# Attention and whitening on one core: a new order of steps, four of eight key blocks in two halves, and a sum kept by DMA

## The chip, the cores and the metric

The kernel runs on one core of a Trainium2 chip. The metric is the device time of one execution in microseconds (us); lower is better. A core has TensorE (PE; PEld is its weight load), VectorE (DVE), ScalarE (ACT), GpSimd (POOL), SyncE (SP, which here only issues DMAs) and 16 DMA engines.

## The reference

For 16 images of 64x64 pixels with 256 channels, a non-local attention block and then a whitening over all pixels, in float32:

```python
theta = x @ w_theta                              # (B, 4096, 32)
phi   = maxpool2x2(x @ w_phi)                    # (B, 1024, 32)
g     = maxpool2x2(x @ w_g)                      # (B, 1024, 128)
attn  = softmax(theta @ phi.T)                   # (B, 4096, 1024)
y     = sigma * (attn @ g) @ w_out + x           # (B, 4096, 256)
f     = y - mean(y)                              # over all 65536 pixels
ff    = (1 - 1e-3) * f @ f.T / (n - 1) + 1e-3 * eye(256)
out   = solve_triangular(cholesky(ff), f) * gamma + beta
```

## The kernel before

The program has an opening (projections of the first image), one long stream over all 16 images, the covariance and its inverse root, and a last stage that reads y back and whitens it. The change concerns the stream and, in the opening, one copy.

In the stream a tile is 512 query pixels, so an image has 8 tiles; 1024 keys are 8 blocks of 128. A **step** q is one key block b of one tile t (q = 8t + b), and an image has 64 steps. Each engine runs its own Python loop over all steps; what an engine does at a step, and in which order, is written there, and semaphores tie the engines together. At step q:

- PE computes `scores_t(q+5)` (L488, keys by queries, into one of two halves of `ps_st`; it waits until ACT has read block q+3), at b = 2 and 4 `project_out` of the tile before (L525 to L527), then `attend(q)`, e times g, summed over the eight blocks in `ps_oy`. Where the block is split (here b = 3 and 7), attend is three matmuls of fp32r halves (L504, L505, L507), otherwise one float32 matmul that the profile shows as two rows of L511. Then PE works on the **item** of the step, if it has one.
- Items use the two halves of `ps_scores` in turn, so an item waits until the one before the last is read. A *chunk* (even steps, L451) gives the scores of 128 queries against all keys, nine chunks ahead of their tile: DVE takes the row maximum (`maximum`, L689), and ACT sums the exponentials (`exp_sum`, L588). A *project* (`PROJ_STEPS`, eight in an image) projects a tile of the next image: theta and phi (L416 to L421), then g (L429 to L431). *moments* (L273, L274) adds y times y, *turn_g* (L438) transposes g.
- ACT exponentiates block q+5 (`exponentiate`, L596); at b = 0 it rounds the tile's output (`split_o`, L602); it also rounds x (`split_x`, L557, two steps after a project), theta (L562) and phi (`stack_phi`, L572 and twice L575).
- DVE has, besides the maximum, `o_lo` (`split_o`, L706, b = 0), the residual (L730, b = 3 and 5, into `y_val`), `weight_scale` (L713, L715, b = 2), the rounding of y (`split_y`, L738), max-pools (L652, L660), lower halves of theta and phi (L668, L674), `split_g` (L681, L683) and `add_moments` (L696).
- POOL makes e_hi and e_lo of the split blocks three steps ahead (`split_e`, L804, L806), the lower halves of x and y (L796, L819), and adds y into a running sum (`sum_y`, L814).
- SP loads x, stores y, and at b = 6 turns the maxima of the tile after next into a row of theta (`turn_max`, L355, four small DMAs), which `scores_t` needs.

```python
def is_split(q): return q % 4 == 3
pe.matmul(acc, g_hi[:, u, b, :], e_hi[:, e_slot, :], start=first, stop=False)   # L504, a split block
pe.matmul(acc, g_val[:, u, b, :], e_val[:, q % RING, :], start=first, stop=last)  # L511, any other
```

Of the kernel before, what the change touches and what calls it, by code (L numbers as in the profile page):

```python
# [19 lines left out]
def attention_whitening_kernel(nc, xT, xN, w_theta, w_phi, w_g, w_out, sigma, gamma, beta, outT):  # L20
# [32 lines left out]
    SPLIT_AHEAD = 3  # L53
# [5 lines left out]
    MOMENT_STEPS = (13, 29, 45, 57)  # L59
    TURN_STEP = 51  # L60
    Y_RING = 4
# [6 lines left out]
    with ExitStack() as ctx:  # L68
# [39 lines left out]
        phi_pool = sb("phi_pool", [P, 2, P])  # L108
        phi_hi = sb("phi_hi", [P, 2, P], F32R)
# [6 lines left out]
        scale = sb("scale", [P, 2, NC])  # L116
# [16 lines left out]
        s_const0 = sem("s_const0")  # L133
        s_const = sem("s_const")
# [27 lines left out]
        s_phi = isem("s_phi")  # L162
# [8 lines left out]
        s_elo = isem("s_elo")  # L171
        s_av = isem("s_av")
# [4 lines left out]
        s_scale = isem("s_scale")  # L177
# [3 lines left out]
        s_ysum = isem("s_ysum")  # L181
# [8 lines left out]
        with nc.Block() as block:  # L190
# [29 lines left out]
            def _(dve):  # L220
# [6 lines left out]
                dve.wait_ge(s_setup_dma, 16 * SETUP_LOADS)  # L227
                tp = [(w_t[:, :, :], slice(k * DA, (k + 1) * DA)) for k in range(3)]
# [26 lines left out]
        def is_split(q):  # L255

            return q % 4 == 3

        def splits(q):
            return sum(is_split(k) for k in range(q))  # L260

# [30 lines left out]
        def stream(img, opening=False, closing=False):  # L292
# [22 lines left out]

            def half_of(kind, k):
                return ps_scores[:, place_of[kind, k] % 2, :]
# [9 lines left out]
            with nc.Block() as block:  # L327
                @block.sync
                def _(sp):
# [27 lines left out]

                    load_xt(2)
                    load_xt(3)
                    if opening:  # L360
                        for k in range(4, TILES + 2):
                            load_xt(k)
                        for t in range(2):
                            turn_max(t)
                        for t in range(2):
                            sp.wait_ge(s_row[t], 16 * NC)
                        return
                    for t in range(3):
                        load_xn(t)
                    for q in range(last_q):  # L370
                        t, b = divmod(q, MB)
                        _n, kind, k = at_step.get(q - 4, (None, None, None))
                        if kind == "project" and k + 4 < loads:
                            load_xt(k + 4)
                        if b == 5 and t >= 1:
# [3 lines left out]
                        if b == 6 and t + 2 < rows:  # L379
                            turn_max(t + 2)  # L380
# [8 lines left out]
                    for k in range(2):  # L389
                        sp.wait_ge(s_row[k], 16 * NC * len(range(2 + k, rows, 2)))  # L390

                @block.tensor
                def _(pe):
# [47 lines left out]
                    def scores(acc, k):  # L441
# [3 lines left out]
                        if c_in == 0:  # L445
                            done = TILES * (1 if opening else image)
                            pe.wait_ge(s_phi, 2 * done)
# [44 lines left out]
                    def attend(q):  # L492
# [8 lines left out]
                        if is_split(q):  # L501
                            e_slot = splits(q) % SPLIT_RING
                            pe.wait_ge(s_ehi, splits(q + 1))
                            pe.matmul(acc, g_hi[:, u, b, :], e_hi[:, e_slot, :], start=first, stop=False)  # L504
                            pe.matmul(acc, g_lo[:, u, b, :], e_hi[:, e_slot, :], start=False, stop=False)  # L505
                            pe.wait_ge(s_elo, splits(q + 1))
# [32 lines left out]
                    for q in range(last_q):  # L539
# [3 lines left out]
                        if b in (2, 4) and t >= 1:  # L543
                            project_out(t - 1, b // 4)
# [8 lines left out]
                def _(act):  # L553
# [11 lines left out]
                    def stack_phi(k):  # L565
# [4 lines left out]
                        if k >= 2:  # L570
                            act.wait_ge(s_philo, k - 1)
# [25 lines left out]

                    def split_o(t):
# [5 lines left out]
                    if opening:  # L604
                        for k in range(TILES + 1):
# [3 lines left out]
                            if k >= 2:  # L609
                                stack_phi(k - 2)  # L610
                        stack_phi(TILES - 1)
# [4 lines left out]
                    for q in range(AHEAD):  # L616
                        exponentiate(q)
                    for q in range(last_q):
# [6 lines left out]
                        for before in (1, 2, 3):  # L625
                            _n, kind, k = at_step.get(q - before, (None, None, None))
                            if kind == "chunk" and before == 1:
                                exp_sum(k)
                            elif kind == "turn_g" and before == 1:
                                copy_g(k)  # L630
                            elif kind == "project" and before == 1:
                                theta_hi(k)
                            elif kind == "project" and before == 2 and k + 2 < loads:
                                split_x(k + 2)
                            elif kind == "project" and before == 3:
                                stack_phi(k)

                @block.vector
                def _(dve):
# [7 lines left out]
                    def pool_phi(k):  # L647
# [4 lines left out]
                        dve.tensor_reduce(pooled(phi_pool[SHIFT:, k % 2, :]),  # L652
# [18 lines left out]
                    def phi_lo(k):  # L671
                        buf, place = which(k)
                        dve.wait_ge(s_phihi, k + 1)
                        dve.tensor_tensor(phi[2 * DA:3 * DA, buf, place * P:(place + 1) * P],  # L674
                                          phi_pool[SHIFT:, k % 2, :],
                                          phi_hi[SHIFT:, k % 2, :].bitcast(F32), ALU.subtract).then_inc(s_philo, 1)

                    def split_g(k):
                        buf = which(k * TILES)[0]
                        dve.wait_ge(s_gval, k + 1)  # L680
                        dve.tensor_copy(g_hi[:, buf, :, :], g_val[:, buf, :, :]).then_inc(s_ghi, 1)  # L681
                        dve.wait_ge(s_ghi, k + 1)
# [15 lines left out]

                    def round_o(t):
# [9 lines left out]
                    def weight_scale(t):  # L709
# [4 lines left out]
                        dve.wait_ge(s_recip, t + 1)  # L714
# [690 lines left out]
```

## Time and profile before

| what | us |
|---|---|
| median of 3 runs (2712.25 to 2713.77) | 2712.88 |
| the profiled execution's own time | 2711.1 |
| its span, from the first to the last instruction | 2709.4 |
| PE, DVE, ACT, POOL busy | 2553.2, 1920.3, 1756.6, 1471.1 |

The profile shows one execution. In a timeline a row is an instruction or several of one form in turn: start, duration, engine, line, operation, output and inputs, shape, and in brackets how long the engine sat idle before it and what released it. PE rows overlap, since matmuls are pipelined: the pace is read from one start to the next. In a view of windows each engine has its busy time and number of instructions. The stream runs from 67.7 to about 2249 us. The 16 DMA engines are busy for 30% of it.

### The profile page before, as it was taken

To read this page: it belongs to the slowest core of one execution; us is meant where nothing else is said; L and a number is where in the kernel's file an instruction comes from. 1 tells how busy PE (TensorE), PEld (TensorE's weight loads), DVE (VectorE), ACT (ScalarE), POOL (GpSimd) and SP (SyncE) were. 2 spreads that over 40 slices of the span, in tenths; PEclk is the share of its full clock that TensorE was granted. 3 is DMA by queue.
4 is the path that set the end of the run, shared out by engine and by line. 5 is a ranking of instruction groups with operands and counts; after the bars stand their busy time and mean duration, and the time that the engine had idled before them with its cause. 6 is when DMAs were issued, how large, how long until landed. Compare 5 with 4: busy or idle time off the path is not lost. (4 is left out here: it accounts for less than half of the span.)

```text
span 2709.4 us, 35436 instructions
## 1 busy us (share of the span) xinstructions
PE 2553.2 (94%) x10883; PEld 1837.4 (68%) x10883; DVE 1920.3 (71%) x2505; ACT 1756.6 (65%) x3091; POOL 1471.1 (54%) x1032
## 2 busy tenths in 40 slices
PE   5999999999999999999999999999999995899998
PEld 3666666666666666666666666666666663688887
DVE  7677777777777777777777777777777653566665
ACT  5667676767666676767667677676767660355555
POOL 3566666666666666666666666666656661111111
PEclk8999999999999999999999999999999996899999
DMA  2323233332323232323232323232322223699995
GB/s 83 109 86 96 91 94 94 90 98 75 110 73 103 84 102 86 102 86 102 86 102 86 102 79 108 79 97 83 101 78 79 78 71 140 220 358 355 356 356 216
DMA packets 167875, 338.18 MB, mean 125 GB/s; under 512 B 85280, under 2 KB 85664, under 8 KB 167712
## 3 DMA queue, kind: packets, MB, share of 16 engines
q1 hardware_dynamic: 149280, 269.09, 32.0%
q0 software_dynamic: 18432, 67.12, 6.1%
q8 instruction: 77, 1.26, 0.2%
q14 instruction: 86, 0.70, 0.1%
HBM read 201.66 MB, written 134.22 MB: 124 GB/s over the span
## 5 line engine op out<-in xcount | busy, mean ns | idle before, releaser
L588 ACT ACTIVATE dump<-ps_scores,neg_max 128x1024 bf16<-128x1024 f32 x512 | 570.2, 1114 | 402.0 <-DVE neg_max L689 399.3
L511 PE MATMUL ps_oy<-e_val,g_val 128*128 128x512 f32 x1536 | 786.1, 593 | 0.0
L596 ACT ACTIVATE e_val<-ps_st 128x512 f32<-128x512 f32 x1024 | 589.5, 597 | 261.3 <-PE ps_st L488 257.2
L689 DVE TENSOR_REDUCE neg_max<-ps_scores 128x1 fp32r<-128x1024 f32 x512 | 623.8, 1219 | 64.7 <-PE ps_scores L451 61.8
L451 PE MATMUL ps_scores<-phi,theta 96*128 96x512 f32 x1024 | 526.9, 596 | 6.2 <-ACT dump L588 6.2
L488 PE MATMUL ps_st<-theta,phi 97*128 97x512 f32 x1024 | 450.2, 440 | 52.8 <-ACT e_val L596 48.8
L796 POOL TENSOR_TENSOR x_lo<-x_raw,x_hi 128x1024 fp32r<-128x1024 f32 x126 | 300.2, 2383 | 318.0 <-ACT x_hi L557 318.0
L819 POOL TENSOR_TENSOR y_split<-y_val,y_split 128x1024 fp32r<-128x1024 f32 x127 | 304.3, 2396 | 224.1 <-DVE y_split L738 224.1
L451 PEld LDWEIGHTS ps_scores<-phi,theta 96*128 96x128 f32 x1024 | 195.7, 192 | 253.4 <-issue 234.6
L806 POOL TENSOR_TENSOR e_lo<-e_val,e_hi 128x512 fp32r<-128x512 f32 x256 | 341.4, 1333 | 20.5
L488 PEld LDWEIGHTS ps_st<-theta,phi 97*128 97x128 f32 x1024 | 192.5, 188 | 180.1 <-ACT e_val L596 116.8
L804 POOL CAST e_hi<-e_val 128x512 fp32r<-128x512 f32 x256 | 159.0, 621 | 279.6 <-ACT e_val L596 279.6
L814 POOL TENSOR_TENSOR y_sum<-y_sum,y_val 128x1024 f32<-128x1024 f32 x128 | 308.0, 2406 | 1.2 <-DVE y_val L730 1.2
L511 PEld LDWEIGHTS ps_oy<-e_val,g_val 128*128 128x128 f32 x1536 | 274.3, 190 | 49.6 <-ACT e_val L596 8.2
L730 DVE SCALAR_TENSOR_TENSOR y_val<-ps_oy,scale,x_nat 128x256 f32<-128x256 f32 x512 | 223.8, 479 | 49.5 <-PE ps_oy L527 41.5
L706 DVE TENSOR_TENSOR o_lo<-ps_oy,o_hi 128x512 fp32r<-128x512 f32 x128 | 88.5, 692 | 235.7 <-ACT o_hi L602 235.6
L1355 DVE TENSOR_TENSOR x_lo<-ps_scores,x_hi 128x1024 fp32r<-128x1024 f32 x128 | 156.8, 1225 | 138.1 <-ACT x_hi L1331 138.1
L273 PE MATMUL ps_scores<-y_split 128*128 128x512 f32 x520 | 229.0, 440 | 22.7 <-ACT dump L588 16.6
L274 PE MATMUL ps_scores<-y_split 128*128 128x384 f32 x520 | 176.7, 340 | 0.0
L1331 ACT CAST x_hi<-ps_scores 128x1024 fp32r<-128x1024 f32 x128 | 130.0, 1015 | 53.0 <-PE ps_scores L1295 50.1
L1284 POOL DMA_DIRECT2D out<-y_val x64 | 34.2, 534 | 237.0 <-DVE y_val L1362 231.9
L525 PE MATMUL ps_oy<-w_o_hi,o_hi 128*128 128x256 f32 x512 | 145.3, 284 | 14.4 <-DVE y_val L730 12.9
(174 smaller groups left out, 4671.5 us busy)
## 6 DMA issues: line engine op xcount, KB each, us to landing
x_raw<-in_xT SPq DMA_DIRECT2D x128, 512.0 KB, 3.6
x_nat<-in_xN SPq DMA_DIRECT2D x128, 512.0 KB, 5.6
y_spill<-y_val SPq DMA_DIRECT2D x127, 512.0 KB, 2.9
theta<-y_spill SPq DMA_DIRECT2D x64, 512.0 KB, 6.3
y_split<-y_spill SPq DMA_DIRECT2D x64, 512.0 KB, 6.4
out<-y_val POOLq DMA_DIRECT2D x64, 512.0 KB, 6.1
out<-x_nat POOLq DMA_DIRECT2D x64, 512.0 KB, 6.1
theta<-neg_max SPq DMA_DIRECT2D x512, 0.5 KB, 3.2
```

The lines of the kernel that those rows point to most:

```text
L273: pe.matmul(acc[:, 0:NT], y2[:, 0:P], y2, **flags)
L451: last = pe.matmul(acc[:, h * NT:(h + 1) * NT], theta[0:SHIFT, image % 2, c_in * P:(c_in + 1) * P], phi[0:SHIFT, image % 2, h * NT:(h + 1) ...
L488: pe.matmul(ps_st[:, q % 2, :], phi[0:SHIFT + 1, u, b * P:(b + 1) * P], theta[0:SHIFT + 1, u, place * NT:(place + 1) * NT], start=True, st ...
L511: pe.matmul(acc, g_val[:, u, b, :], e_val[:, q % RING, :], start=first, stop=last).then_inc(s_av, 1)
L588: act.activation(dump[:, k % 2, :], half_of("chunk", k), ACT.Exp, bias=neg_max[:, t % TURNS, j:j + 1].bitcast(F32), accum_out=total[:, t % ...
L596: act.activation(e_val[:, q % RING, :], ps_st[:, q % 2, :], ACT.Exp).then_inc(s_e, 1)
L689: dve.tensor_reduce(neg_max[:, t % TURNS, j:j + 1], half_of("chunk", k), AX.X, ALU.max, negate=True).then_inc(s_max, 1)
L730: last = dve.scalar_tensor_tensor(y_val[:, t % 3, j, :], out, scale[:, t % 2, j:j + 1], x_nat[:, t % 3, j, :], ALU.mult, ALU.add)
L796: pool.tensor_tensor(x_lo[:, k % 2, :, :], x_raw[:, k % 2, :, :], x_hi[:, k % 2, :, :].bitcast(F32), ALU.subtract).then_inc(s_xlo, 1)
L806: pool.tensor_tensor(e_lo[:, splits(q) % SPLIT_RING, :], e_val[:, q % RING, :], e_hi[:, splits(q) % SPLIT_RING, :].bitcast(F32), ALU.subtr ...
L814: pool.tensor_tensor(y_sum[:, :, :], y_sum[:, :, :], y_val[:, t % 3, :, :], ALU.add).then_inc(s_ysum, 1)
L819: pool.tensor_tensor(y_split[:, t % Y_RING, :, C:], y_val[:, t % 3, :, :], y_split[:, t % Y_RING, :, 0:C].bitcast(F32), ALU.subtract).then ...
```

## The change

Blocks b = 1, 4, 6, 7 of each tile are split (before 3 and 7). Rounding e to e_hi is done by POOL for 1, 4 and 7 and by ACT for 6 (`round_e`); the rest e_lo by DVE for 1 and 4 (`rest_e`) and by POOL for 6 and 7. Steps of rounding x and phi are tables of their own, the moments' steps move, and the order within a step changes on each engine. Of a project PE does the g part one step later. The second copy of phi is a DMA from SP in place of ACT's (`second_phi`). The factor sigma goes into w_out once, so that `scale` falls away. The sum of y is an accumulating DMA from POOL's queue. `split_g` becomes two pieces at steps 55 and 59. SP turns the maxima first in step b = 7.

```diff
-    MOMENT_STEPS = (13, 29, 45, 57)
+    MOMENT_STEPS = (15, 29, 43, 59)
+    XHI_STEPS = (4, 10, 13, 19, 28, 29, 34, 42)
...
+    SPLIT = (1, 4, 6, 7)
+    REST_ON_VECTOR = (1, 4)
+    HALF_ON_SCALAR = (6,)
...
+                dve.tensor_scalar(w_o[:, :], w_o[:, :], sig[:, 0:1], None, ALU.mult).then_inc(s_wscaled, 1)
...
-            return q % 4 == 3
+            return q % MB in SPLIT
...
+                    def second_phi(k):
+                        sp.wait_ge(s_phihi, k + 1)
+                        sp.dma_start(phi[DA:2 * DA, buf, cols].bitcast(F32),
+                                     phi[0:DA, buf, cols].bitcast(F32)).then_inc(s_phi2[buf], 16)
...
                     for q in range(last_q):
                         t, b = divmod(q, MB)
+                        if b == 7 and t + 2 < rows:
+                            turn_max(t + 2)
...
-                        if b == 5 and t >= 1:
+                        if b == 7 and t >= 1:
                             store_y(t - 1)
...
                         attend(q)
+                        if due(q - 1, "project") is not None:
+                            item_rest(at_step[q - 1][0])
                         if q in at_step and q > 0:
                             item(at_step[q][0])
-                            item_rest(at_step[q][0])
+                            if at_step[q][1] == "moments":
+                                item_rest(at_step[q][0])
...
-                        act.copy(phi_hi[SHIFT:, k % 2, :], phi_pool[SHIFT:, k % 2, :]).then_inc(s_phihi, 1)
-                        act.wait_ge(s_phihi, k + 1)
-                        for m in range(2):
-                            act.copy(phi[m * DA:(m + 1) * DA, buf, cols],
-                                     phi_hi[SHIFT:, k % 2, :].bitcast(F32)).then_inc(s_phi, 1)
+                        act.copy(phi[0:DA, buf, cols], phi_pool[:, k % 2, :]).then_inc(s_phihi, 1)
...
+                        act.copy(e_hi[:, splits(q) % SPLIT_RING, :], e_val[:, q % RING, :]).then_inc(s_ehi_act, 1)
...
+                        dve.tensor_tensor(e_lo[:, slot, :], e_val[:, q % RING, :], e_hi[:, slot, :].bitcast(F32),
+                                          ALU.subtract).then_inc(s_elo_dve, 1)
...
-                        dve.wait_ge(s_recip, t + 1)
-                        dve.tensor_scalar(scale[:, t % 2, :], recip[:, t % 2, :], sig[:, 0:1], None,
-                                          ALU.mult).then_inc(s_scale, 1)
...
+                        k = due(q - 1 - 1, "project")
+                        if k is not None:
+                            pool_g(k)
+                        if q + REST_AHEAD < last_q and is_split(q + REST_AHEAD):
+                            rest_e(q + REST_AHEAD)
...
-                            pool.wait_ge(s_ysum, t)
-                        pool.tensor_tensor(y_sum[:, :, :], y_sum[:, :, :], y_val[:, t % 3, :, :],
-                                           ALU.add).then_inc(s_ysum, 1)
+                            pool.wait_ge(s_ysum, 16 * t)
+                        pool.dma_start(y_sum[:, :, :], y_val[:, t % 3, :, :], accum_op=ALU.add).then_inc(s_ysum, 16)
...
+                        for ahead in range(SPLIT_AHEAD if q else 0, SPLIT_AHEAD + 1):
+                            if q + ahead < last_q and is_split(q + ahead):
+                                split_e(q + ahead)
                         if b == 5 and t >= 1:
-                            split_y(t - 1)
-                        if b == 1 and t >= 2:
-                            sum_y(t - 2)
+                            sum_y(t - 1)
+                        if b == 0 and t >= 2:
+                            split_y(t - 2)
```

How the order moves at three places. ACT, from step 23 into step 24 of the first image, where the third tile ends (`x_hi` is the rounding of x, `o_hi` that of the tile's output, `dump,total` is `exp_sum`); first before, then the change:

```order
L588 ACTIVATE dump,total<-ps_scores,neg_max 128x1024
L557 CAST x_hi<-x_raw 128x1024
L602 CAST o_hi<-ps_oy 128x512
L596 ACTIVATE e_val<-ps_st 128x512
L572 CAST phi_hi<-phi_pool 32x128
L575 CAST phi<-phi_hi 32x128 x2
```

```order
L635 ACTIVATE dump,total<-ps_scores,neg_max 128x1024
L658 CAST o_hi<-ps_oy 128x512
L643 ACTIVATE e_val<-ps_st 128x512
L623 CAST phi<-phi_pool 32x128
L643 ACTIVATE e_val<-ps_st 128x512
```

The rounding of x no longer stands between the sum and `o_hi`, and one copy of phi stands where three did.

DVE, the seventh tile of the first image (no project in it) up to the eighth tile's `o_lo`; before, then the change:

```order
L706 TENSOR_TENSOR o_lo<-ps_oy,o_hi 128x512
L689 TENSOR_REDUCE neg_max<-ps_scores 128x1
L713 RECIPROCAL recip<-total 128x4
L715 TENSOR_SCALAR scale<-recip,sig 128x4
L730 SCALAR_TENSOR_TENSOR y_val<-ps_oy,scale,x_nat 128x256 x2
L689 TENSOR_REDUCE neg_max<-ps_scores 128x1
L730 SCALAR_TENSOR_TENSOR y_val<-ps_oy,scale,x_nat 128x256 x2
L738 CAST y_split<-y_val 128x4x256
L689 TENSOR_REDUCE neg_max<-ps_scores 128x1
L681 CAST g_hi<-g_val 128x1024
L683 TENSOR_TENSOR g_lo<-g_val,g_hi 128x1024
```

```order
L756 TENSOR_REDUCE neg_max<-ps_scores 128x1
L777 TENSOR_TENSOR e_lo<-e_val,e_hi 128x512
L794 RECIPROCAL recip<-total 128x4
L808 SCALAR_TENSOR_TENSOR y_val<-ps_oy,recip,x_nat 128x256 x2
L756 TENSOR_REDUCE neg_max<-ps_scores 128x1
L808 SCALAR_TENSOR_TENSOR y_val<-ps_oy,recip,x_nat 128x256 x2
L756 TENSOR_REDUCE neg_max<-ps_scores 128x1
L777 TENSOR_TENSOR e_lo<-e_val,e_hi 128x512
L756 TENSOR_REDUCE neg_max<-ps_scores 128x1
L816 CAST y_split<-y_val 128x4x256
L745 CAST g_hi<-g_val 128x1024
L787 TENSOR_TENSOR o_lo<-ps_oy,o_hi 128x512
```

Two e_lo are new in a tile, `scale` is gone, the rounding of y moves behind the last maximum, and g_lo no longer follows g_hi.

POOL, a tile late in the first image; before, then the change:

```order
L804 CAST e_hi<-e_val 128x512
L806 TENSOR_TENSOR e_lo<-e_val,e_hi 128x512
L819 TENSOR_TENSOR y_split<-y_val,y_split 128x4x256
L804 CAST e_hi<-e_val 128x512
L806 TENSOR_TENSOR e_lo<-e_val,e_hi 128x512
L814 TENSOR_TENSOR y_sum<-y_sum,y_val 128x1024
```

```order
L903 CAST e_hi<-e_val 128x512
L916 DMA y_sum<-y_val 128x1024
L903 CAST e_hi<-e_val 128x512
L920 TENSOR_TENSOR y_split<-y_val,y_split 128x4x256
L908 TENSOR_TENSOR e_lo<-e_val,e_hi 128x512
L903 CAST e_hi<-e_val 128x512
L908 TENSOR_TENSOR e_lo<-e_val,e_hi 128x512
```

The addition becomes the issue of a DMA, and one more rounding comes in.

## Rows read from the trace of the kernel before

**Rows 1.** Windows: one image in the middle, and the last image; busy us and instructions per engine, granted clock, DMA share, GB/s

```profile
core 0: us, PE busy (x) PEld busy (x) DVE busy (x) ACT busy (x) POOL busy (x), PEclk, DMA share, GB/s
1014.00:1152.00 138.00, 132.66 (x539) 92.83 (x539) 103.40 (x135) 96.18 (x179) 88.23 (x57) 1.00 0.30 92
2130.00:2234.00 104.00, 104.00 (x418) 70.99 (x417) 63.21 (x92) 68.99 (x124) 66.80 (x47) 1.00 0.24 77
```

**Rows 2.** PE's timeline: a split block, a whole one, and one image's first and next turn_g

```profile
1007.52 0.40 PE L504 MATMUL ps_oy<-e_hi,g_hi 128*128 128x512 f32 x1
...
1008.22 0.40 PE L488 MATMUL ps_st<-theta,phi 97*128 97x512 f32 x1
...
1014.29 1.04 PE L438 MATMUL ps_scores<-ident,g_pool 128*128 128x128 f32 x8
...
1017.68 1.02 PE L511 MATMUL ps_oy<-e_val,g_val 128*128 128x512 f32 x2
...
1018.78 1.02 PE L511 MATMUL ps_oy<-e_val,g_val 128*128 128x512 f32 x2
...
1151.96 0.49 PE L438 MATMUL ps_scores<-ident,g_pool 128*128 128x128 f32 x3
```

**Rows 3.** Timeline of that image: PE's pauses, and what stands ahead of their releasers

```profile
1018.98 1.95 DVE L681 CAST g_hi<-g_val 128x1024 fp32r<-128x1024 f32 x1
...
1024.96 0.50 PE L273 MATMUL ps_scores<-y_split 128*128 128x512 f32 x1 [1.11 <-ACT dump L588]
...
1091.67 1.11 ACT L588 ACTIVATE dump<-ps_scores,neg_max 128x1024 bf16<-128x1024 f32 x1 [0.92 <-DVE neg_max L689]
...
1092.78 1.03 ACT L557 CAST x_hi<-x_raw 128x1024 fp32r<-128x1024 f32 x1
1093.71 0.58 ACT L602 CAST o_hi<-ps_oy 128x512 fp32r<-128x512 f32 x1
...
1094.19 0.61 ACT L596 ACTIVATE e_val<-ps_st 128x512 f32<-128x512 f32 x1
...
1094.85 0.50 PE L488 MATMUL ps_st<-theta,phi 97*128 97x512 f32 x1 [1.38 <-ACT e_val L596]
...
1134.01 2.02 DVE L715 TENSOR_SCALAR scale<-recip,sig 128x4 f32<-128x4 f32 x1
...
1136.86 0.39 PE L525 MATMUL ps_oy<-w_o_hi,o_hi 128*128 128x256 f32 x1 [0.92 <-DVE y_val L730]
```

**Rows 4.** PE's waits for ACT in that image: us in total, times, longest

```profile
PE ps_st L488 <- ACT e_val L596: 3.3, 4, 1.4
```

**Rows 5.** Single lines of DVE: shortest, median and longest duration in ns

```profile
L674 DVE TENSOR_TENSOR phi<-phi_pool,phi_hi x128: 279/977/2282, 23.2 to 2096.5; 32x128 fp32r<-32x128 f32 x128
L715 DVE TENSOR_SCALAR scale<-recip,sig x128: 229/230/2042, 71.2 to 2229.3; 128x4 f32<-128x4 f32 x128
L706 DVE TENSOR_TENSOR o_lo<-ps_oy,o_hi x128: 691/692/693, 90.1 to 2240.5; 128x512 fp32r<-128x512 f32 x128
```

**Rows 6.** Groups of instructions over the execution: busy us, mean ns of one | idle before

```profile
L715 DVE TENSOR_SCALAR scale<-recip,sig 128x4 f32<-128x4 f32 x128 | 89.3, 698 | 4.5
L674 DVE TENSOR_TENSOR phi<-phi_pool,phi_hi 32x128 fp32r<-32x128 f32 x128 | 142.2, 1112 | 17.7 <-ACT phi_hi L572 15.6
L796 POOL TENSOR_TENSOR x_lo<-x_raw,x_hi 128x1024 fp32r<-128x1024 f32 x126 | 300.2, 2383 | 318.0 <-ACT x_hi L557 318.0
L660 DVE TENSOR_REDUCE g_pool<-ps_scores 128x128 f32<-128x512 f32 x128 | 88.5, 692 | 17.5 <-PE ps_scores L431 12.9
L689 DVE TENSOR_REDUCE neg_max<-ps_scores 128x1 fp32r<-128x1024 f32 x512 | 623.8, 1219 | 64.7 <-PE ps_scores L451 61.8
```

**Rows 7.** DMA issues: line, KB each, median us from issue to landing

```profile
y_spill<-y_val SPq DMA_DIRECT2D x127, 512.0 KB, 2.9
out<-y_val POOLq DMA_DIRECT2D x64, 512.0 KB, 6.1
theta<-neg_max SPq DMA_DIRECT2D x512, 0.5 KB, 3.2
```

More of the change, by code:

```diff
@@ L314, in stream, with projected, due @@
             rows = tiles if closing else tiles + 2
+            project_at = {step: k for step, kind, k in items if kind == "project"}
+            def projected(q, steps, later=0):
+                image, step = divmod(q - later, STEPS)
+                if step not in steps:
+                    return None
+                return project_at.get(image * STEPS + PROJ_STEPS[steps.index(step)])
+            def due(step, kind):
+                _n, there, k = at_step.get(step, (None, None, None))
+                return k if there == kind else None
             def half_of(kind, k):
@@ L623, in _ @@
                             exponentiate(q + AHEAD)
[L625 to L636, printed above, removed]
+                        k = due(q - 1, "chunk")
+                        if k is not None:
+                            exp_sum(k)
+                        k = due(q - 1, "project")
+                        if k is not None:
+                            theta_hi(k)
+                        k = due(q - 1, "turn_g")
+                        if k is not None:
+                            copy_g(k)
+                        if q + SPLIT_AHEAD < last_q and is_split(q + SPLIT_AHEAD):
+                            round_e(q + SPLIT_AHEAD)
+                        k = projected(q, PHI_STEPS)
+                        if k is not None:
+                            phi_hi(k)
+                        k = projected(q, XHI_STEPS)
+                        if k is not None and k + 2 < loads:
+                            split_x(k + 2)
                 @block.vector
@@ L759, in _ @@
                                 split_g(0)
+                                split_g_lo(0)
                         return
+                    for q in range(REST_AHEAD):
+                        if is_split(q):
+                            rest_e(q)
                     for q in range(last_q):
                         t, b = divmod(q, MB)
+                        if b == 0 and t >= 1:
+                            split_o(t - 1)
                         if b in (3, 5) and t >= 1:
-                            residual(t - 1, b // 5)
@@ new lines, in _ @@
+                        k = due(q - 0 - 1, "moments")
+                        if k is not None:
+                            add_moments(k)
+                        if b == 7 and t >= 1:
+                            split_y(t - 1)
+                        k = projected(q, PHI_STEPS, 1)
+                        if k is not None:
+                            phi_lo(k)
+                        k = due(q - 4, "turn_g")
+                        if k is not None:
+                            split_g(k)
@@ L785, in _ @@
+                        k = due(q - 8, "turn_g")
+                        if k is not None:
+                            split_g_lo(k)
                     round_o(tiles - 1)
```

146 lines of the change are left out of this document (93 added, 53 removed).

## The prediction

> **What bounds the kernel now.** First the windows [rows 1]: in an image PE is busy for 132.66 of 138.00 us, DVE for 103.40, ACT for 96.18, POOL for 88.23, with 30% of the DMA engines. PE bounds, at a granted clock of 1.00, its upper level. In the last image, which projects nothing, PE shows no idle time at all, so a pause there has to be looked for by pace.
>
> Then PE's own pace [rows 2]. A split block takes from its first matmul to the next instruction 8.22 - 7.52 = 0.70 us, so one fp32r matmul of 512 columns takes 0.233. A whole block with one `scores_t` behind it takes 18.78 - 17.68 = 1.10; less 0.23 that is 0.87. The image lasts from turn_g to turn_g, 1151.96 - 1014.29 = 137.67 us.
>
> Then PE's pauses. The image has 5.3 us of idle time, in six places. Four of them, 3.3 us, are `scores_t` waiting for an exponential [rows 4]; one is the moments waiting 1.11 for `exp_sum`, one `project_out` waiting 0.92 for the residual [rows 3]. By pace a pause is 0.15 longer than the bracket says, since a modelled end lies behind the pace: L511 starts at 1092.45 in the image's timeline, 0.87 later the next could start, and it starts at 1094.85, 1.53 later, with 1.38 in its bracket. So an image loses 5.3 + 6 x 0.15 = 6.2 us, and 15 images are alike.
>
> What stands ahead of each releaser [rows 3] is the point. ACT did `exp_sum`, then the rounding of x (1.03), then `o_hi` (0.58), and only then the exponential that PE waited for. DVE rounded all of g (1.95, with its lower half right behind) while a maximum waited. And `scale`, four numbers per partition, took 2.02 ahead of a residual; its shortest is 0.23 [rows 5].
>
> **The change, part by part.**
>
> *Attend.* Per tile four blocks are split where two were. Two blocks per tile, 256 in all, go from 0.87 to 0.70: 256 x 0.167 = **43 us less** on PE, and all of it counts, since PE bounds.
>
> *The six pauses.* In ACT's new order no rounding of x stands between `exp_sum` and `o_hi` at the end of a tile, and it is always the last of its step: the four pauses should go. `scale` is gone, since sigma sits in w_out: the pause of 0.92 goes. The two pieces of g stand four steps apart: that of 1.11 goes. 15 x 6.2 = 93 us less, if nothing came in their place.
>
> *What comes in their place.* (a) In a tile without a project, the chain from the last chunk through maximum (1.22), `exp_sum` (1.11), `o_hi` (0.58) and the next exponential (0.61), with 0.3 for four handings-on, is 3.8 us [rows 3, 6]. Now steps 7, 0 and 1 of PE, in which it must fit, take 0.93 + 1.57 + 0.93 = 3.43, since block 1 is split; they took 3.60. That is a pause of 0.4, about 1.5 us per image in four such tiles. (b) The moments at step 29 use the half of the project at 27. Its pool of g now stands behind the maximum of chunk 28: 1.22 + 0.69 + 0.2 = 2.1 us [rows 6], and PE has only 0.23 + 0.87 = 1.10 before the item: 1.0 per image. (c) `rest_e` can start behind a POOL instruction that holds it up. Its own duration I take from `o_lo`, the same shape, 0.69 [rows 5]. The wait is not to be seen yet. phi's lower half, also of two tiles in SBUF, takes 0.28 at its shortest, 1.11 in the mean and 2.28 at its longest [rows 5, 6]: a mean wait of 0.83. Bounds for `rest_e` are thus 0.69 and 0.69 + 2.38, a whole x_lo [rows 6]; 0.69 + 0.6 is my value, nearest to phi's mean, less a little since POOL no longer adds y. At step 6 of a project's tile x_lo stands right ahead of it, then the pool of g comes 2 us too late for the next chunk but one; at other places nothing is lost. Two such places, lost or won by some tenths of a us: 1.4 per image, between 0 and 3.8. Together 3.9 per image, so the net of the pauses is 15 x (6.2 - 3.9) = **35 us less**. In the last image nothing went, and (a) comes seven times, less about 1 that it had by pace: **2 more**.
>
> *Load of the others.* DVE per tile has 103.4/8 = 12.9 us; less `scale` (0.70 in the mean [rows 6]), plus two `rest_e` of 1.29, it has 14.8 of some 16.6. It stays under PE, though not by much. ACT loses two of three copies of phi and gets one rounding of e, like `o_hi` 0.58: even. POOL gets one rounding more per tile and loses the addition of y, as long as x_lo: lighter than before. All this lies beside PE.
>
> *Queues.* The accumulating DMA moves 512 KB on POOL's queue. The nearest rows are 2.9 (a store from SP) and 6.1 (a store from POOL, in the busy last stage) [rows 7]. The next one waits for it, but only a tile, 16.6 us, later, and the residual that overwrites its source two tiles later. Its issue waits for the residual in step 5; behind it stands at most x_lo, which a project needs two steps on. So it is free in the stream. On SP the maxima (3.2 to land [rows 7]) stand ahead of loads that wait for x_lo and of the store, one step later than before, and the row is wanted four steps after: free. The new phi DMA waits for ACT's rounding at step 42 and is wanted at step 46; 2.9 to land against some 8 us of PE: free.
>
> *Ends.* In the opening the first chunk waits for the last phi DMA, 2.9 less two short copies: **2 more**, between 1 and 3. At the stream's end the last accumulating DMA lands 2.9 to 6.1 after its issue, where POOL's addition and DVE's slowed rounding took 4: **2 more**, between 0 and 3.
>
> *Sum.* The profiled execution's own 2711.1 - 43 - 35 + 2 + 2 + 2 = 2639. It stands 1.8 under the median of the runs: **2641 us**.
>
> **A rule against it.** The rows say that a DVE instruction with two SBUF inputs sometimes takes up to 2.0 us longer (phi, 0.28 to 2.28), about what is left of a POOL instruction of 2.38 [rows 5, 6]. The Trainium skill, SBUF — State Buffer, "Who interferes with whom", says why: such an instruction and a GpSimd one that reads SBUF exclude each other for a whole instruction, and whoever issues first wins. This would make `rest_e` the worst kind of work to give to DVE; by it alone, with x_lo always first, the sum would be that of the first rival. The rows have it first only in part of the cases, and I hold to their mean.
>
> **The rivals.**
>
> 1. *DVE becomes the bound through e_lo: slower.* If each `rest_e` waits for a whole POOL instruction, 2.38, DVE has 12.9 - 0.7 + 2 x 3.07 = 18.3 us per tile, 147 per image against 137.7: 15 x 9 = 135 more, 2850. It decides from a mean wait of 2.5 us per `rest_e` on, for 12.9 - 0.7 + 2 x (0.69 + 2.5) passes 17.2, a tile of before; with the pauses that an engine at its limit brings, from some 1.8. For it: the longest rows of phi and `scale`. Against: their mean waits are 0.83 and 0.47. Chance 0.09.
> 2. *The pauses only move.* DVE at 90% answers late, and PE loses as much as before or somewhat more, 6 to 9 us per image; only attend's 43 remain or part of them. 2711 - 43 + 6 + 2 = 2676, between 2665 and 2707. For it: the chains above have only some tenths of slack. Against: each of the six old causes is gone. Chance 0.27.
> 3. *The new order closes almost all pauses.* Then 93 go for 15 to 30 new: 2595, between 2575 and 2605. For it: the last image shows that PE can run a tile without a pause. Chance 0.10.
> 4. *The accumulating DMA is slow.* If it takes longer than a tile, POOL stands in front of the next one, and each us over 16.6 costs 127. The rows of 512 KB end at 6.1; it would have to be nearly three times that. Chance 0.02, slower.
>
> **How the numbers follow.** The forecast, with 2605 to 2665 as its own range (net pauses of 1 to 4 us per image either way of 2.3, ends by their bounds), has 0.49; rival 2 has 0.27, rival 3 0.10, rivals 1 and 4 together 0.11, and 0.03 is left for no change. A measurement of this kernel tells about 0.2%, 5 us, from no change. Faster: 0.49 + 0.27 + 0.10 = 0.86; same 0.03; slower 0.11. The range takes the forecast and most of rival 2 and a little of rival 3: 2600 to 2703.
>
> **What would show it.** Right: turn_g to turn_g near 132.7 us; L511's rows down to 1024; no `scores_t` pause behind a rounding of x; e_lo on DVE near 1.3 us in the mean; the sum's DMA landing within 7 us; DVE near 118 us of an image. Wrong: e_lo on DVE over 2 us and DVE without idle time (rival 1); as many us of PE pauses as now, at other places (rival 2); POOL waiting in front of the accumulating DMA (rival 4).

## The result, and the profile after

The changed kernel takes 2620.56 us (median of 4 runs, 2618.81 to 2622.54), the kernel before, on the same chip, 2712.57 (4 runs): a ratio of 0.9663, 95% interval 0.9646 to 0.968. That is 92 us less, where 72 were forecast. The profiled execution has a span of 2617.1.

The image's window, beside [rows 1]: PE idles for 1.9 us where it idled for 5.3, DVE is busy for 105.5 of 131.5 us, not for the 118 forecast, POOL for less than before, and the DMA engines for 47%, not 30%.

```profile
core 0: us, PE busy (x) PEld busy (x) DVE busy (x) ACT busy (x) POOL busy (x), PEclk, DMA share, GB/s
970.30:1101.80 131.50, 129.62 (x554) 95.68 (x552) 105.52 (x143) 92.89 (x171) 81.78 (x64) 1.00 0.47 128
```

The timeline of that image, beside [rows 2, 3]: from turn_g to turn_g 131.49 us (132.7 forecast), and the two large pauses that are left, each with the DVE rows ahead of it.

```profile
970.31 1.03 PE L482 MATMUL ps_scores<-ident,g_pool 128*128 128x128 f32 x8
...
1009.94 0.69 DVE L787 TENSOR_TENSOR o_lo<-ps_oy,o_hi 128x512 fp32r<-128x512 f32 x1 [0.83 <-ACT o_hi L658]
...
1010.67 0.69 DVE L716 TENSOR_REDUCE phi_pool<-ps_scores 32x128 f32<-32x512 f32 x1
...
1011.39 0.68 DVE L732 TENSOR_TENSOR theta<-ps_scores,theta 32x512 fp32r<-32x512 f32 x1
...
1012.10 1.22 DVE L756 TENSOR_REDUCE neg_max<-ps_scores 128x1 fp32r<-128x1024 f32 x1
...
1013.25 0.68 DVE L724 TENSOR_REDUCE g_pool<-ps_scores 128x128 f32<-128x512 f32 x1
...
1014.07 0.70 PE L495 MATMUL ps_scores<-phi,theta 96*128 96x512 f32 x2 [0.83 <-DVE g_pool L724]
...
1055.84 1.23 DVE L756 TENSOR_REDUCE neg_max<-ps_scores 128x1 fp32r<-128x1024 f32 x1 [0.28 <-PE ps_scores L495]
...
1056.97 0.68 DVE L724 TENSOR_REDUCE g_pool<-ps_scores 128x128 f32<-128x512 f32 x1
...
1057.76 0.47 PE L289 MATMUL ps_scores<-y_split 128*128 128x512 f32 x1 [0.87 <-issue]
...
1101.80 1.04 PE L482 MATMUL ps_scores<-ident,g_pool 128*128 128x128 f32 x8
```

Chunk 10 (step 10) waits until DVE has pooled the g of project 7, behind `o_lo`, phi, theta and a maximum. The moments at step 29 wait for the g of project 27, behind a maximum; the bracket names no releaser, but the row ahead of it, `g_pool`, ends as they start.

Lines of DVE and groups, beside [rows 5, 6] (shortest/median/longest in ns; then busy us, mean ns | idle before). `e_lo` on DVE takes 0.95 us in the mean, not 1.29. phi's lower half fell from 1.11 to 0.38, while the rounding of y, at most 1.44 before, now reaches 2.54. The float32 rows are 1024, as forecast, and in the whole execution the profile names one wait of PE for an exponential, of 0.3 us, beside 3.3 per image in [rows 4] (two of 0.09 in an image are too short to be listed there).

```profile
L777 DVE TENSOR_TENSOR e_lo<-e_val,e_hi x256: 669/692/3181, 70.7 to 2135.1; 128x512 fp32r<-128x512 f32 x128
L739 DVE TENSOR_TENSOR phi<-phi_pool,phi x128: 274/283/2284, 23.2 to 2008.6; 32x128 fp32r<-32x128 f32 x128
L816 DVE CAST y_split<-y_val x128: 675/980/2540, 104.1 to 2149.9; 128x1024 fp32r<-128x1024 f32 x128
```

```profile
L777 DVE TENSOR_TENSOR e_lo<-e_val,e_hi 128x512 fp32r<-128x512 f32 x256 | 244.2, 954 | 18.5 <-POOL e_hi L903 17.1
...
L739 DVE TENSOR_TENSOR phi<-phi_pool,phi 32x128 fp32r<-32x128 f32 x128 | 49.1, 384 | 11.8 <-ACT phi L623 8.1
L561 PE MATMUL ps_oy<-e_val,g_val 128*128 128x512 f32 x1024 | 524.2, 593 | 0.0
```

```profile
PE ps_st L532 <- ACT e_val L643: 0.3, 1, 0.3
```

DMAs, beside [rows 7] (KB each, median us to landing): the sum lands in about a third of a tile, the copy of phi in 2.5; a row of maxima takes 4.1 where it took 3.2.

```profile
y_sum<-y_val POOLq DMA_DIRECT2D x128, 512.0 KB, 5.5
...
theta<-neg_max SPq DMA_DIRECT2D x512, 0.5 KB, 4.1
phi<-phi SPq DMA_DIRECT2D x128, 16.0 KB, 2.5
```

### The profile page after: what moved, and what is told of

It is laid out like the page before. It is cut to its first block and busy times, and to the rows that moved or that the text cites. A ratio compares the mean times of both kernels' runs of the same rounds, so it can differ in the third digit from the quotient of the medians.

```text
span 2617.1 us, 36721 instructions
## 1 busy us (share of the span) xinstructions
PE 2509.4 (96%) x11139; PEld 1887.7 (72%) x11139; DVE 1965.7 (75%) x2634; ACT 1708.7 (65%) x2963; POOL 1369.2 (52%) x1160
## 3 DMA queue, kind: packets, MB, share of 16 engines
q8 instruction: 79, 1.29, 0.2%
## 5 line engine op out<-in xcount | busy, mean ns | idle before, releaser
L561 PE MATMUL ps_oy<-e_val,g_val 128*128 128x512 f32 x1024 | 524.2, 593 | 0.0
L532 PE MATMUL ps_st<-theta,phi 97*128 97x512 f32 x1024 | 470.6, 460 | 7.6 <-PEq L944 3.7
L495 PE MATMUL ps_scores<-phi,theta 96*128 96x512 f32 x1024 | 390.4, 463 | 17.8 <-DVE g_pool L724 11.6
L903 POOL CAST e_hi<-e_val 128x512 fp32r<-128x512 f32 x384 | 263.7, 687 | 255.5 <-ACT e_val L643 145.5
L777 DVE TENSOR_TENSOR e_lo<-e_val,e_hi 128x512 fp32r<-128x512 f32 x256 | 244.2, 954 | 18.5 <-POOL e_hi L903 17.1
L808 DVE SCALAR_TENSOR_TENSOR y_val<-ps_oy,recip,x_nat 128x256 f32<-128x256 f32 x512 | 221.3, 474 | 40.7 <-PE ps_oy L577 37.4
L561 PEld LDWEIGHTS ps_oy<-e_val,g_val 128*128 128x128 f32 x1024 | 186.2, 191 | 32.0 <-issue 0.5
L551 PE MATMUL ps_oy<-e_hi,g_hi 128*128 128x512 f32 x512 | 203.5, 397 | 0.0
L552 PE MATMUL ps_oy<-e_hi,g_lo 128*128 128x512 f32 x512 | 202.2, 395 | 0.0
L557 PE MATMUL ps_oy<-e_lo,g_hi 128*128 128x512 f32 x512 | 202.2, 395 | 0.0
```

The costliest lines, as they stand in the source:

```text
L495: last = pe.matmul(acc[:, h * NT:(h + 1) * NT], theta[0:SHIFT, image % 2, c_in * P:(c_in + 1) * P], phi[0:SHIFT, image % 2, h * NT:(h + 1) ...
L532: pe.matmul(ps_st[:, q % 2, :], phi[0:SHIFT + 1, u, b * P:(b + 1) * P], theta[0:SHIFT + 1, u, place * NT:(place + 1) * NT], start=True, st ...
L777: dve.tensor_tensor(e_lo[:, slot, :], e_val[:, q % RING, :], e_hi[:, slot, :].bitcast(F32), ALU.subtract).then_inc(s_elo_dve, 1)
L903: pool.tensor_copy(e_hi[:, splits(q) % SPLIT_RING, :], e_val[:, q % RING, :]).then_inc(s_ehi, 1)
```

## The experiments

All times are medians of four runs. "Pauses" are PE's, over 0.2 us, in a middle image, by pace, as in the prediction: before 1.26, 0.39, 1.53, 0.42, 1.53, 1.18 (6.3 us); after 0.25, 0.99, 1.03, 0.25 (2.5 us).

### Do the terms add? The split alone, and the order alone

The kernel before with every second block split (at the first step POOL also rounds the blocks that no earlier step did):

```diff
-            return q % 4 == 3
+            return q % 2 == 1
```

> The kernel before with every second block split (1, 3, 5, 7), both halves made by POOL, and nothing else of the change. Theory (the terms add): 256 blocks at 0.167 go and the six pauses of an image stay as they are: 2713 - 43 = 2670, and POOL, at 88.2/8 = 11.0 us per tile, gets two pairs of 0.62 and 1.33 more, 14.9 of 16.9. Rival (the old order cannot carry it: the shorter steps meet the same chains on ACT and DVE, and e stands behind x_lo and the sum on POOL): less than 25 us gained, 2688 or more, with new pauses ahead of the split attends.

2726.9 us, ratio 1.0054 (1.0038 to 1.0071): slower than before. PE does 2.7 us less per image, and all of it comes back: the pauses are 0.46, 1.00, 0.73, 0.50, 0.45, 1.86, 0.86, 1.87, 1.18 and 0.25, 9.2 us. Four of the old six are longer by 0.33 to 0.44, and four small ones are new, one of them (0.46) ahead of a split attend, for POOL's `e_lo`. Timeline at a tile's end:

```profile
1099.63 1.03 ACT L557 CAST x_hi<-x_raw 128x1024 fp32r<-128x1024 f32 x1
...
1100.57 0.58 ACT L602 CAST o_hi<-ps_oy 128x512 fp32r<-128x512 f32 x1
...
1101.04 0.61 ACT L596 ACTIVATE e_val<-ps_st 128x512 f32<-128x512 f32 x1
...
1101.70 0.49 PE L488 MATMUL ps_st<-theta,phi 97*128 97x512 f32 x1 [1.69 <-ACT e_val L596]
```

ACT's chain is as long as it was, and PE arrives earlier. The rival held.

Not all of the loss is pauses. In four images of this execution the granted clock fell to 0.50 behind the first of the long pauses, and such an image takes 139.7 us where the others take 138.3. By that estimate some 6 of the 14 us lost are the clock's. PE's row behind the pause, and a window behind it (its last three columns are the granted clock, the DMA share and GB/s):

```profile
269.37 0.49 PE L488 MATMUL ps_st<-theta,phi 97*128 97x512 f32 x1 [1.70 <-ACT e_val L596]
```

```profile
270.50:273.50 3.00, 3.00 (x7) 1.74 (x6) 2.90 (x5) 2.10 (x4) 3.00 (x3) 0.50 0.43 128
```

The other corner, the change without its split:

```diff
-    SPLIT = (1, 4, 6, 7)
-    REST_ON_VECTOR = (1, 4)
-    HALF_ON_SCALAR = (6,)
+    SPLIT = (3, 7)
+    REST_ON_VECTOR = ()
+    HALF_ON_SCALAR = ()
```

> The changed kernel with blocks 3 and 7 alone split, as before, both halves by POOL; order, moments, sums and copies as changed. Theory (attend is 43 us of the 92): 2620 + 43 = 2663, less up to 8 for the two pauses of 0.25 per image that stand behind short steps: 2655 to 2663. Rival (the longer steps hide pauses that are open now, the two of 1.0 per image too): 2663 - 38 = 2625 to 2645.

2639.24 us, ratio 0.9733 (0.9717 to 0.9749). The rival again: the image takes 132.7 us, with pauses of 0.48 and 1.02 alone; the 0.99 ahead of chunk 10 is gone. The steps are longer here, and DVE makes no `e_lo`; as that pause grows to 1.37 where `e_lo` alone leaves DVE (the run of 2653 below), the longer steps are the likelier cause.

| us | two blocks split | four blocks split |
|---|---|---|
| old program | 2712.6 | 2726.9 |
| new program | 2639.2 | 2620.6 |

So the new order and copies are worth 73 us, and the split 19 on top of them; alone it costs 14. The columns differ in more than a number: the old program splits blocks 1, 3, 5 and 7, all on POOL, the new one 1, 4, 6 and 7, with ACT and DVE taking a part.

### What the accumulating DMA is for

The changed kernel with POOL adding y, at the same place:

```diff
-                        pool.dma_start(y_sum[:, :, :], y_val[:, t % 3, :, :], accum_op=ALU.add).then_inc(s_ysum, 16)
+                        pool.tensor_tensor(y_sum[:, :, :], y_sum[:, :, :], y_val[:, t % 3, :, :],
+                                           ALU.add).then_inc(s_ysum, 1)
```

> The changed kernel with the running sum of y added by POOL again, at the same place of the program, in place of the accumulating DMA. Theory (POOL is light, 81.8/8 = 10.2 us per tile; with 2.4 more 12.6 of 16.4, all beside PE): 2615 to 2630. Rival (the instruction of two SBUF tiles on POOL holds up DVE's e_lo and POOL's own): e_lo on DVE goes from 0.95 to 1.3 or more in the mean, and 0.3 to 0.6 per tile come as PE pauses, 2655 to 2690.

2757.91 us, ratio 1.0161 (1.0144 to 1.0178): 137 us more than the change, beyond what either theory gave. The image takes 139.5 to 142.7 us, with eight pauses, up to 1.97. One of them, in the timeline:

```profile
1107.09 0.61 POOL L903 CAST e_hi<-e_val 128x512 fp32r<-128x512 f32 x1
...
1107.66 2.41 POOL L916 TENSOR_TENSOR y_sum<-y_sum,y_val 128x1024 f32<-128x1024 f32 x1
...
1107.73 2.88 DVE L777 TENSOR_TENSOR e_lo<-e_val,e_hi 128x512 fp32r<-128x512 f32 x1 [0.28 <-POOL e_hi L903]
...
1111.36 1.22 DVE L756 TENSOR_REDUCE neg_max<-ps_scores 128x1 fp32r<-128x1024 f32 x1
1112.50 0.68 DVE L724 TENSOR_REDUCE g_pool<-ps_scores 128x128 f32<-128x512 f32 x1
...
1113.33 0.47 PE L495 MATMUL ps_scores<-phi,theta 96*128 96x512 f32 x1 [1.77 <-DVE g_pool L724]
```

DVE waits for POOL's `e_hi`. As that ends, POOL starts the sum at once, and DVE's `e_lo` 0.07 later; `e_lo` ends 0.54 after the sum has. Everything behind it on DVE is 2.2 late. The Trainium skill, SBUF — State Buffer, "Who interferes with whom", says that issue order decides who blocks; the trace agrees, as the sum was 0.07 ahead. The next run tries it: the same sum at another place.

```diff
-                        if b == 5 and t >= 1:
-                            sum_y(t - 1)
+                        if b == 1 and t >= 2:
+                            sum_y(t - 2)
```

> The sum of y added by POOL, as in the run that took 2758, but in step 1 of the next tile but one, behind the lower half of y, in place of step 5 behind the rounding of e for the next tile. POOL's work is the same. Theory (order: in step 5 the sum starts right behind the e_hi that DVE waits for, so DVE's e_lo, which comes free at the same moment, loses to it for its whole 2.4; in step 1 nothing of DVE comes free by POOL's instruction just ahead): e_lo back to about 1.0 in the mean, 2625 to 2660. Rival (amount: any 2.4 us more per tile on POOL, two tiles read from SBUF, hold DVE up as often): e_lo 1.4 or more in the mean, 2710 or more.

2685.14 us, ratio 0.9893 (0.9877 to 0.991), between the two theories: the place is worth 73 of the 137 us, and 64 are left with the sum at the other place. The means of `e_lo` on DVE go with it, 0.95 with the DMA, 1.55 and 1.14 with the sum on POOL; first the sum in step 5, then in step 1:

```profile
L777 DVE TENSOR_TENSOR e_lo<-e_val,e_hi 128x512 fp32r<-128x512 f32 x256 | 396.6, 1549 | 18.6 <-POOL e_hi L903 17.2
```

```profile
L777 DVE TENSOR_TENSOR e_lo<-e_val,e_hi 128x512 fp32r<-128x512 f32 x256 | 291.5, 1139 | 20.3 <-POOL e_hi L903 18.9
```

The 64 are not POOL's load alone, for in step 1 the sum meets another DVE instruction with two tiles of SBUF, phi's lower half: 0.97 in the mean, beside 0.38 with the DMA, and twice in an image 2.36. The first of these stands at the head of the work that the moments at step 29 wait for (the residual, a maximum, ACT's sum and theta, a second maximum, the pool of g). By pace that pause is 2.24 in place of 1.03:

```profile
1077.56 2.83 POOL L916 TENSOR_TENSOR y_sum<-y_sum,y_val 128x1024 f32<-128x1024 f32 x1
1078.18 2.37 DVE L739 TENSOR_TENSOR phi<-phi_pool,phi 32x128 fp32r<-32x128 f32 x1
...
1088.29 0.50 PE L289 MATMUL ps_scores<-y_split 128*128 128x512 f32 x1 [2.08 <-issue]
```

Behind it the granted clock falls to 0.50 in ten of fourteen images, which take 136.0 us in place of 134.6: by that estimate some 15 of the 64 us are the clock's.

Then the sum on POOL in step 5, with blocks 3 and 7 alone split, so that DVE makes no `e_lo` (the edits of the second and the third experiment together):

> The sum added by POOL in step 5 as in the run that took 2758, and blocks 3 and 7 alone split, by POOL, so that DVE makes no e_lo. Theory (the sum hurts through e_lo on DVE): little over the 2639 of the same kernel with the accumulating DMA: 2640 to 2665. Rival (the sum hurts by standing on POOL in front of x_lo, of e for PE, and of DVE's other work): 2639 + 60 or more, 2700 and up.

2636.72 us, ratio 0.9714 (0.9697 to 0.973), beside 2639.24 with the DMA. Where DVE has no `e_lo` and only two blocks are split, the sum on POOL costs nothing. With the trace of the run of 2758 this puts its cost down to the `e_lo` on DVE, as far as these runs go: the longer steps of the two whole blocks leave DVE and POOL more time as well, and no run here has the sum on POOL, four split blocks and no `e_lo` on DVE.

And all `e_lo` on POOL:

```diff
-    REST_ON_VECTOR = (1, 4)
+    REST_ON_VECTOR = ()
```

> The changed kernel with all four e_lo of a tile made by POOL, none by DVE; the sum stays a DMA. POOL gets 2 x 1.29 per tile, 10.2 + 2.6 = 12.8 of 16.4, DVE loses 2 x 0.95. Theory (e_lo on DVE is not free: it makes DVE late in tiles with projects, so that the pause of 0.99 is DVE's): that pause shrinks, 2605 to 2625. Rival (POOL is late instead: e_lo is ready behind x_lo and y, and attend waits): 2635 to 2680.

2652.96 us, ratio 0.9776 (0.976 to 0.9793): 32 more than the change, in the rival's range, though not by its way. No attend waits; PE waits mostly for `o_lo` and `g_pool` of DVE, with pauses of 0.27, 0.85, 1.37, 0.41, 1.03, 0.41, 0.25 and 0.58 (the last, for the DMA of the maxima, in two images alone). DVE, with less to do, is later. POOL reads two tiles more often, which is the likely reason, and DVE's rounding of y goes to 1.55 in the mean (1.09 in the change) and phi's lower half to 0.70 (0.38).

### The old pauses, put back one at a time

The factor sigma multiplied into the reciprocal again, in step 2 (w_out is left as it is):

```diff
+                        dve.wait_ge(s_recip, t + 1)
+                        dve.tensor_scalar(scale[:, t % 2, :], recip[:, t % 2, :], sig[:, 0:1], None,
+                                          ALU.mult).then_inc(s_scale, 1)
```

> The changed kernel with sigma multiplied into the reciprocal again, four numbers per partition in step 2 of a tile, and w_out left as it is. Theory of the forecast (one residual in an image waits for it, 0.92 + 0.15): 2620 + 16 = 2636 (2630 to 2645), with a pause ahead of project_out. Rival (in the new order POOL is idle or waits in step 2, so it takes 0.23 and nothing waits): 2618 to 2626.

2626.19 us, ratio 0.9675 (0.9659 to 0.9692), whose interval overlaps that of the change: at the rival's edge, and hardly to be told from no cost. There is no pause ahead of `project_out`, and the line reads (beside 698 ns in the mean before):

```profile
L795 DVE TENSOR_SCALAR scale<-recip,sig x128: 229/229/1131, 73.8 to 2146.0; 128x4 f32<-128x4 f32 x128
```

Before, the `scale` of 2.02 at 1134.01 [rows 3] ended with POOL's addition of y, which the change takes off POOL:

```profile
1133.50 2.50 POOL L814 TENSOR_TENSOR y_sum<-y_sum,y_val 128x1024 f32<-128x1024 f32 x1
```

In the profiled executions (2629.05 us, and 2618.81 of the change) an image takes 132.2 us in the mean with `scale` and 131.5 without, so that a few us are likelier than none.

The rounding of x back at its old steps:

```diff
-    XHI_STEPS = (4, 10, 13, 19, 28, 29, 34, 42)
+    XHI_STEPS = (3, 9, 13, 19, 23, 29, 33, 39)
```

> The changed kernel with the eight roundings of x on ACT back at the steps of before (two after each project: 3, 9, 13, 19, 23, 29, 33, 39), still last in their step. Theory of the forecast (the rounding ahead of the tile's output was what the exponential and PE waited for): at steps 23 and 39, the last of a tile, it stands ahead of o_hi again, 15 x 2 x 1.5 = 45 more, 2666 (2650 to 2685), with scores_t pauses near 1.5 behind it. Rival (in the new order ACT has the time): 2618 to 2635.

2682.19 us, ratio 0.9898 (0.9881 to 0.9915): 62 more, in the theory's range. The old picture is back at steps 24 and 40, with 0.99 and 1.00 in place of the 1.5 expected:

```profile
1077.32 1.04 ACT L610 CAST x_hi<-x_raw 128x1024 fp32r<-128x1024 f32 x1
...
1078.26 0.58 ACT L658 CAST o_hi<-ps_oy 128x512 fp32r<-128x512 f32 x1
...
1078.74 0.61 ACT L643 ACTIVATE e_val<-ps_st 128x512 f32<-128x512 f32 x1
...
1079.39 0.50 PE L532 MATMUL ps_st<-theta,phi 97*128 97x512 f32 x1 [0.83 <-ACT e_val L643]
```

So these two make some 30 of the 62 us, and the range was met in part by what the theory did not have. The rest is new: the pause ahead of the moments grows from 1.03 to 2.03, and behind it the granted clock often falls to 0.50 for a while: from turn_g to turn_g ten of fourteen images take 136.1 us, the other four 134.6 (one of these, the last, although the clock fell, as two of its other pauses are missing).

Both pieces of g rounded in step 55:

```diff
-                        k = due(q - 8, "turn_g")
+                        k = due(q - 4, "turn_g")
                         if k is not None:
                             split_g_lo(k)
```

> The changed kernel with both pieces of g rounded in step 55. Theory of the forecast (g must be cut in two pieces apart): the lower piece, 2.0, stands ahead of o_lo at step 56, and PE waits for it at project_out or for the exponential: 1 to 1.9 per image, 2635 to 2650. Rival (the pause of before went because the moments moved from step 57 to 59, and the pieces could stay together): 2618 to 2626.

2687.43 us, ratio 0.9909 (0.9892 to 0.9925): 67 more, over twice what the theory gave. The lower piece of g, two tiles of SBUF, meets POOL's lower half of y and takes 3.27 instead of 2.0, `o_lo` comes behind it, PE waits 3.06, and then its clock falls (in most images; three take 134.5 us in place of 136.2). The timeline of DVE, and windows behind the pause, which ends at 1011.68:

```profile
1007.76 3.27 DVE L750 TENSOR_TENSOR g_lo<-g_val,g_hi 128x1024 fp32r<-128x1024 f32 x1
1010.95 0.68 DVE L787 TENSOR_TENSOR o_lo<-ps_oy,o_hi 128x512 fp32r<-128x512 f32 x1
```

```profile
1012.00:1013.00 1.00, 1.00 (x9) 0.76 (x7) 1.00 (x2) 0.21 (x1) 0.00 (x0) 0.99 0.04 16
1013.00:1014.00 1.00, 1.00 (x3) 0.49 (x2) 1.00 (x4) 1.00 (x3) 0.00 (x0) 0.50 0.00 0
1014.00:1016.00 2.00, 2.00 (x6) 1.20 (x5) 1.41 (x2) 1.58 (x3) 0.87 (x1) 0.50 0.00 0
1016.00:1017.00 1.00, 1.00 (x5) 0.57 (x4) 0.03 (x1) 0.94 (x1) 0.95 (x2) 0.80 0.00 0
1017.00:1018.00 1.00, 1.00 (x6) 0.89 (x5) 0.00 (x0) 0.26 (x2) 0.97 (x1) 1.00 0.00 0
```

### The two pauses that are left

The pool of g ahead of the maximum at steps 9 and 29:

```diff
+                        g_first = q % STEPS in (9, 29)
+                        k = due(q - 1 - 1, "project")
+                        if k is not None and g_first:
+                            pool_g(k)
                         k = due(q - 1, "chunk")
                         if k is not None:
                             maximum(k)
...
-                        if k is not None:
+                        if k is not None and not g_first:
                             pool_g(k)
```

> The changed kernel; at steps 9 and 29 of an image DVE pools g ahead of the chunk's maximum instead of behind it. Theory: the two pauses of an image (0.99 ahead of chunk 10, 1.03 ahead of the moments) are the wait for this pool alone; both go, 15 x 2.0 = 30 us, 2590 (2586 to 2598), and turn_g to turn_g falls from 131.5 to 129.5. Rival: the maximum, 0.68 later, hands the delay to the sum on ACT and the exponential behind it, and PE waits there: 2608 to 2622.

2608.13 us, ratio 0.9614 (0.9598 to 0.963), the rival's edge. The pause ahead of the moments is gone. That ahead of chunk 10 became 0.59 ahead of project 11 (for the sum of exponentials of chunk 8) and 0.88 ahead of chunk 14. Step 29 alone (`q % STEPS == 29`):

> The changed kernel; DVE pools g ahead of the maximum at step 29 alone. Theory (the pause ahead of the moments is this one wait, and the maximum there has time): 15 x 1.03 = 15 less, 2605 (2602 to 2610). Rival (it moves on within the tile, as the other did): 2612 to 2622.

2605.07 us, ratio 0.9608 (0.9592 to 0.9624): 15 less than the change, as the theory had it.

Both, and the pool of phi ahead of `o_lo` at step 8, where DVE sat idle for 0.83:

```diff
+                        phi_first = q % STEPS == 8
+                        k = due(q - 1, "project")
+                        if k is not None and phi_first:
+                            pool_phi(k)
                         if b == 0 and t >= 1:
                             split_o(t - 1)
```

> As the run that took 2608 (pool of g first at steps 9 and 29), and at step 8 DVE pools phi ahead of the tile's o_lo, in the 0.8 us in which it waits for o_hi. Theory (at steps 8 to 14 DVE is what PE waits for, 0.59 + 0.88 in that run; 0.69 of it now falls into idle time): 0.7 to 1.4 per image less, 2588 to 2599. Rival (the wait for o_hi is not DVE's own: phi is not ready there, or the pause stands elsewhere again): 2605 to 2615.

2601.82 us, ratio 0.9596 (0.958 to 0.9612), the lowest median here, 19 under the change, and between the two theories; its interval overlaps that of step 29 alone. The 0.59 is gone, the 0.89 ahead of chunk 14 stays:

```profile
1010.10 0.59 ACT L615 CAST theta<-ps_scores 96x512 fp32r<-96x512 f32 x1
...
1010.72 0.68 DVE L732 TENSOR_TENSOR theta<-ps_scores,theta 32x512 fp32r<-32x512 f32 x1 [2.07 <-ACT theta L615]
...
1013.36 0.68 DVE L724 TENSOR_REDUCE g_pool<-ps_scores 128x128 f32<-128x512 f32 x1
...
1014.19 0.70 PE L495 MATMUL ps_scores<-phi,theta 96*128 96x512 f32 x2 [0.72 <-DVE g_pool L724]
```

It is the next project's pool of g, late because DVE waited 2.07 for ACT's theta first. That this pool too should go ahead of its maximum was not tried.

## Why the prediction was right, and where not

The forecast of 2641 was 20 us too high, with the right sign and the mechanism of its likeliest case; the time lies in that case's own range. That it is no further off is in part luck: by the four programs above, the split brought 19 us where 43 stood in the sum and the rest 73 where 35 stood, and the 6 added for the ends did not show, so that 24 too much and 38 too little cancel in part. Its steps:

- *Attend, 43 us, "all of it counts".* This step failed. PE does the work in so much less time, but it reaches the same chains earlier: alone the split costs 14 us (some 6 of them by the clock), in the new program it brings 19. PE's busy time bounds the image only where ACT and DVE have slack, and the prediction counted shorter steps against one chain, (a), alone.
- *The six pauses go.* They did, and the new program alone is worth 73 us, twice the 35 net that stood in the sum. Putting the rounding of x back brings the old pause back, at 1.0 where it was 1.5. For `scale` the cause was wrong: it was held up by POOL's addition of y, and with that addition in a DMA it costs next to nothing, so the pause of 0.92 goes without removing the multiplication. Whether removing it alone would do in the old order was not tried. That g had to be cut in two was right, and in the new order worth four times the 1.1 forecast, the fall of the clock included.
- *What comes in their place, 3.9 per image.* The term that was mis-sized: 2.5. (a) 0.25 in two of the four plain tiles, not 0.4 in each. (b) 1.03 ahead of the moments for 1.0 forecast, shown by its removal (15 us). (c) nothing by `e_lo`, though two places in the image have it wait 1.4 and 2.5; in its stead 0.99 ahead of chunk 10, through `o_lo`, phi, theta, the maximum and g. The 1.4 too much is 21 us in 15 images, the size of the miss. This is bookkeeping in part: 2.7 from attend and 3.8 from the pauses make 6.5, and the image fell by 6.2.
- *Load.* DVE at 105.5 per image, not 118: `e_lo` at 0.95, not 1.29, and phi's lower half at 0.38, not 1.11, as POOL no longer adds y: with the sum back on POOL it is 0.58 (step 5) or 0.97 (step 1).
- *Queues and ends.* The sum's DMA is hidden, as forecast (5.5 us against a tile of 16.4), which ends rival 4. The prediction had POOL's relief as a matter of load; as far as these runs go it is the condition for `e_lo` on DVE. The opening's 2 us did not show: the first image, from turn_g to turn_g, gained 6.1 like the others. Nor did the 4 us of the last image and the stream's end: behind the last turn_g the program takes 593.7 us, where it took 594.9.
- *Rival 1* did not occur, but its mechanism is real: with the sum on POOL the kernel is slower than before. Its point of decision was far off. It wanted a mean wait of 2.5 us, or 1.8 with pauses; but its own sum passes 17.2 from a wait of 1.8 on, as 2.5 is that wait and the 0.69 together. In the run, 0.86 was enough (1.55 less 0.69), with DVE busy for 114.7 of 139.5 us, since what counts is which work stands behind the one that waits.

Left open: some 0.3 us per image between the pauses and the measured fall, whether the sum would be free at some third place on POOL beside an `e_lo` on DVE, and how many us `scale` costs.

## What to carry to other kernels

Taking work from the engine that bounds pays only as far as the chains on the other engines have slack; before counting it, lay each chain beside the shorter steps, one by one. When work moves to DVE with two operands in SBUF, look at which instruction POOL starts at the moment that this work comes free, not at POOL's load: one sum right behind its releaser made 73 us here, and at its other place it met the next such instruction, phi's. A removed pause is worth its length only where the next chain on the same engine is not already behind it.

## What the runs showed of the hardware

A pause of PE can cost more than itself. In five runs the granted clock fell from 1.00 to 0.50, from 2.4 to 1.2 GHz, behind a pause, while PE worked without a further one, and the image took 1.4 to 1.7 us longer. It did not follow every time that the same pause stood at the same place. Of fourteen images from turn_g to turn_g it fell behind 3.06 (the run of 2687) in eleven, behind 2.03 (2682) in eleven, behind 2.24 (2685) in ten, and behind 1.86 (the split alone) in three. In the run of 2758 it fell once in six images, behind 1.93 (140.9 us, beside 139.5 in an image where it stayed; 138.4 in the last one), and in three images twice (142.6), also behind 1.00 and 0.69 that stand 2.2 us apart. Before, with pauses up to 1.53, and in the change, with up to 1.03, it stayed at 1.00 from 87 us to the end of the stream. What decides it in one image and not in the next these runs do not show.
